# Two gated graph layers: layer norm by VectorE's statistics instructions, another order of the last row's gates, one buffer for the gates' input and a ring of eleven loads

### Which function is being tuned?

```python
def _layernorm(x, axis=-1, eps=1e-05):
    m = jnp.mean(x, axis=axis, keepdims=True)
    v = jnp.var(x, axis=axis, keepdims=True)
    return (x - m) / jnp.sqrt(v + eps)

def _ggc(x, adj, W, wih, whh, bih, bhh):
    m = adj @ (x @ W)
    gi = m @ wih.T + bih
    gh = x @ whh.T + bhh
    i_r, i_z, i_n = jnp.split(gi, 3, axis=-1)
    h_r, h_z, h_n = jnp.split(gh, 3, axis=-1)
    r = jax.nn.sigmoid(i_r + h_r)
    z = jax.nn.sigmoid(i_z + h_z)
    n = jnp.tanh(i_n + r * h_n)
    return (1.0 - z) * n + z * x

h = jax.nn.relu(_ggc(x, adj, W1, wih1, whh1, bih1, bhh1))
g = jax.nn.relu(_ggc(h, adj, W2, wih2, whh2, bih2, bhh2))
return _layernorm(x + g)
```

### What was edited?

Four things change. The layer norm's mean and variance come from VectorE's `bn_stats` on each of the eight groups of 64 features and `bn_aggr` on each result, in a step of its own (`STATS`) behind `NORM`; GpSimd no longer squares, and it only centres, takes the power and scales. In the model that orders the steps, `STATS`, `CENTER`, `ROOT` and `NEXT_X` give way to a step that becomes ready within a given time. The last row's gates are multiplied in the order r, z, n, and the steps that read them follow it. The gates' input has one buffer and not two, so its writers wait for the gates of the row before. The ring has eleven slots.

```diff
--- before.py
+++ after.py
@@ -18,7 +18,7 @@
 NQ = 4
 JH = KT // 2
 EPS = 1e-5
-RING = 10
+RING = 11
 
 
 ROWS = [(0, (0,)), (0, (1,))] + [(q, (0, 1)) for q in range(1, NB)]
@@ -48,11 +48,14 @@
 
 PASSES, LOAD, X_LOAD, LANDING, HANDOVER = 0.43, 2.49, 0.8, 2.0, 0.08
 LENGTH = dict(ODD=1.2, SAVE=1.3, V=1.3, SIG_R=0.7, SIG_Z=1.4, TANH=0.75, RELU=0.65, SPREAD=3.4,
-              FLUSH=2.9, CLOSE=2.9, OPEN=1.4, SUM=1.4, PRE=1.5, MIX=1.45, NORM=1.4, VAR=0.9, LAST=4.6,
-              NEXT_X=0.8, KEEP_V=1.3, CENTER=2.5, ROOT=4.0, GATES=2.85, TURN=0.75)
+              FLUSH=2.9, CLOSE=2.9, OPEN=1.4, SUM=1.4, PRE=1.5, MIX=1.45, NORM=0.75, STATS=2.1, LAST=2.8,
+              NEXT_X=0.8, KEEP_V=1.3, CENTER=1.1, ROOT=4.0, GATES=2.85, TURN=0.75)
 ENGINE = dict(GATES="PE", TURN="PE", ODD="ACT", V="ACT", SIG_R="ACT", SIG_Z="ACT", TANH="ACT", RELU="ACT", SPREAD="DVE",
-              SAVE="DVE", FLUSH="DVE", CLOSE="DVE", OPEN="DVE", SUM="DVE", PRE="DVE", MIX="DVE", NORM="DVE",
-              VAR="DVE", LAST="DVE", NEXT_X="POOL", KEEP_V="POOL", CENTER="POOL", ROOT="POOL")
+              SAVE="DVE", FLUSH="DVE", CLOSE="DVE", OPEN="DVE", SUM="DVE", PRE="DVE", MIX="DVE", NORM="DVE", STATS="DVE",
+              LAST="DVE", NEXT_X="POOL", KEEP_V="POOL", CENTER="POOL", ROOT="POOL")
+
+
+CAN_WAIT = dict(STATS=1.3, CENTER=0.8, ROOT=0.8, NEXT_X=0.5)
 
 
 
@@ -192,31 +195,32 @@
                 *([(("SAVE", g.q + 1),)] if g.kind != "L" else []))
     for row in rows:
         i, l1 = row.index, row.layer == 0
-        two = [(("GATES", i - 2),)] if i > 1 else []
+        freed = [(("GATES", i - 1),)] if i else []
 
         def one(name):
             return [((name, i - 1),)] if i and (name, i - 1) in needs else []
 
         if l1:
             if looked_ahead(row.q):
-                add("OPEN", row, unit_end(row.open_end), *two, *one("OPEN"))
+                add("OPEN", row, unit_end(row.open_end), *freed, *one("OPEN"))
             else:
-                add("ODD", row, unit_end(row.open_end), *two)
+                add("ODD", row, unit_end(row.open_end), *freed)
                 add("OPEN", row, (("ODD", i), -0.6), *one("OPEN"))
             if i:
                 add("SAVE", row, unit_end(row.end), *one("SAVE"))
                 add("SUM", row, unit_end(row.end), (("OPEN", i),), *one("SUM"))
-            add("V", row, *two, *one("V"), *([(("NEXT_X", i - 1), 2.0)] if row.q else []))
+            add("V", row, *freed, *one("V"), *([(("NEXT_X", i - 1), 2.0)] if row.q else []))
         else:
-            add("CLOSE", row, unit_end(row.end), *two, *one("CLOSE"), *([(("FLUSH", groups[row.group - 1].index),)]
+            add("CLOSE", row, unit_end(row.end), *freed, *one("CLOSE"), *([(("FLUSH", groups[row.group - 1].index),)]
                 if not groups[row.group - 1].closing else []))
-            add("V", row, *two, (("RELU", row.q + 1),), *one("V"))
+            add("V", row, *freed, (("RELU", row.q + 1),), *one("V"))
         summed = ("CLOSE", i) if row.layer else ("SUM" if i else "OPEN", i)
         flushed = [(("FLUSH", g.index),) for g in groups if l1 and g.pair in ("rz", "n") and g.last < row.end]
         add("GATES", row, (summed,), (("V", i),), *flushed, *one("SIG_Z"), *one("PRE"), *one("GATES"))
+        z_before_n = 0.95 if row is rows[-1] else 0.0
         add("SIG_R", row, (("GATES", i), -1.85), *one("PRE"), *one("SIG_R"))
-        add("PRE", row, (("GATES", i), -0.95), (("SIG_R", i),), *one("TANH"), *one("PRE"))
-        add("SIG_Z", row, (("GATES", i),), *one("MIX"), *one("SIG_Z"))
+        add("PRE", row, (("GATES", i), z_before_n - 0.95), (("SIG_R", i),), *one("TANH"), *one("PRE"))
+        add("SIG_Z", row, (("GATES", i), -z_before_n), *one("MIX"), *one("SIG_Z"))
         add("KEEP_V", row, (("SIG_Z", i), -0.7), *one("KEEP_V"))
         add("TANH", row, (("PRE", i),), *one("MIX"), *one("TANH"))
         add("MIX", row, (("TANH", i),), (("KEEP_V", i), -0.7), *one("MIX"),
@@ -229,12 +233,12 @@
         else:
             add("TURN", row, (("MIX", i),), *one("TURN"))
             add("NORM", row, (("TURN", i),), *one("NORM"))
+            add("STATS", row, (("NORM", i),), *one("STATS"))
             if row is rows[-1]:
-                add("LAST", row, (("NORM", i),))
+                add("LAST", row, (("STATS", i),))
             else:
-                add("CENTER", row, (("NORM", i),), *one("CENTER"))
-                add("VAR", row, (("CENTER", i),), *one("VAR"))
-                add("ROOT", row, (("VAR", i),), *one("ROOT"))
+                add("CENTER", row, (("STATS", i),), *one("CENTER"))
+                add("ROOT", row, (("CENTER", i),), *one("ROOT"))
 
 
     for u in units:
@@ -293,7 +297,7 @@
         if step[0] == "GATES" and turned:
             if ("NORM", N1 + turned - 1) not in end:
                 return None
-            at = max(at, end["NORM", N1 + turned - 1] - 2.5)
+            at = max(at, end["NORM", N1 + turned - 1] - 1.9)
         if step[0] == "TURN":
             if ("SIG_Z", gated - 1) not in end:
                 return None
@@ -310,9 +314,11 @@
             at = can_go(step)
             if at is not None:
                 at = max(at, free[ENGINE[step[0]]])
-                if best is None or (at, 0) < best[:2]:
-                    best = (at, 0, step)
+                later = at + CAN_WAIT.get(step[0], 0.0)
+                if best is None or (later, 0) < best[:2]:
+                    best = (later, 0, step)
         at, _, step = best
+        at -= CAN_WAIT.get(step[0], 0.0)
         if step[0] == "unit":
             end[step] = free["PE"] = at + PASSES * len(products(units[n]))
             n += 1
@@ -351,7 +357,7 @@
 
         h_keep = sb("h_keep", [P, NB, HALF])
         x_keep = sb("x_keep", [P, HALF])
-        gate_in = sb("gate_in", [P, 2, CH])
+        gate_in = sb("gate_in", [P, CH])
         closing = sb("closing", [P, HALF])
         r_gate = sb("r_gate", [P, HALF])
         z_gate = sb("z_gate", [P, HALF])
@@ -359,7 +365,9 @@
         new = sb("new", [P, HALF])
         z_less = sb("z_less", [P, HALF])
         fresh = sb("fresh", [P, HALF])
-        stats = sb("stats", [P, NB, 4, KT])
+        moments = sb("moments", [P, 2, KT, 6])
+        stats = sb("stats", [P, NB, KT, 2])
+        root = sb("root", [P, NB, KT])
         minus_half = sb("minus_half", [P, KT])
         w_gate = sb("w_gate", [P, 2, 3 * D])
         bias = sb("bias", [P, 2, 6])
...
@@ -497,21 +501,21 @@
 
             def move_odd(row):
                 act.wait_ge(unit_used, row.open_end)
-                if row.index > 1:
-                    act.wait_ge(gates_ready, 3 * (row.index - 1))
+                if row.index:
+                    act.wait_ge(gates_ready, 3 * row.index)
                 for h in row.halves:
-                    act.activation(gate_in[0:D, row.index % 2, cols(h)], open_acc[h][D:P, :], ACT.Copy).then_inc(odd_kept, 1)
+                    act.activation(gate_in[0:D, cols(h)], open_acc[h][D:P, :], ACT.Copy).then_inc(odd_kept, 1)
 
             def copy_v(row):
-                if row.index > 1:
-                    act.wait_ge(gates_ready, 3 * (row.index - 1))
+                if row.index:
+                    act.wait_ge(gates_ready, 3 * row.index)
                 if row.layer:
                     act.wait_ge(h_ready, row.q + 2)
                 else:
                     act.wait_ge(x_keep_loaded, 16 * (row.q + 1))
                 source = h_keep[:, row.q, :] if row.layer else x_keep[:, :]
                 for h in row.halves:
-                    done = act.activation(gate_in[D:P, row.index % 2, cols(h)], source[own(h), :], ACT.Copy)
+                    done = act.activation(gate_in[D:P, cols(h)], source[own(h), :], ACT.Copy)
                 done.then_inc(v_copied, 1)
 
             def sigmoid_r(row):
@@ -524,7 +528,7 @@
                                bias=bias_sum[lanes(row), row.layer, 0:1]).then_inc(r_ready, 1)
 
             def sigmoid_z(row):
-                act.wait_ge(gates_ready, 3 * row.index + 3)
+                act.wait_ge(gates_ready, 3 * row.index + (2 if row is rows[-1] else 3))
                 if row.index:
                     act.wait_ge(new_ready, row.index)
                 act.activation(z_gate[lanes(row), :], z_acc[lanes(row), :], ACT.Sigmoid,
...
@@ -657,12 +661,12 @@
                     if h:
                         then_next(ins)
                 for h in range(2):
-                    ins = dve.tensor_tensor(gate_in[0:D, row.index % 2, cols(h)], pairs[g.pair][h][own(1 - h), :],
+                    ins = dve.tensor_tensor(gate_in[0:D, cols(h)], pairs[g.pair][h][own(1 - h), :],
                                             closing[own(h), :], ALU.add)
                 ins.then_inc(group_summed, 1)
 
             def pre_tanh(row):
-                dve.wait_ge(gates_ready, 3 * row.index + 2)
+                dve.wait_ge(gates_ready, 3 * row.index + (3 if row is rows[-1] else 2))
                 dve.wait_ge(r_ready, row.index + 1)
```

(87 more changed lines are left out.)

### What does the profiler show before the change?

How to read it: one execution, slowest core, us unless ns; L and a number is a source line. 1 busy time by engine, 2 the same in 40 slices (tenths; PEclk the granted TensorE clock), 3 DMA queues, 4 the chain that set the end, 5 groups by cost and what they waited for, 6 DMA issues and landing times.

```text
span 986.0 us, 10525 instructions
## 1 busy us (share of the span) xinstructions
PE 946.0 (96%) x4388; PEld 318.4 (32%) x4388; DVE 247.0 (25%) x434; ACT 74.7 (8%) x116; POOL 74.9 (8%) x86
## 2 busy tenths in 40 slices
PE   6689999999999999999999999999999999999993
PEld 1223433333333333333333333333333333333331
DVE  0022242114122311312310124011340121436366
ACT  1020020001000100100100001000110000112131
POOL 2000000000000000000000000000000000017345
PEclk9999999999999999999999999999999999999997
DMA  9999999999999999999979999999989999999980
GB/s 363 421 421 420 421 420 421 421 421 420 421 421 421 419 421 420 420 391 423 420 316 382 392 421 420 411 401 422 421 341 384 393 421 421 421 421 421 422 355 32
DMA packets 55757, 393.09 MB, mean 399 GB/s; under 512 B 6400, under 2 KB 6432, under 8 KB 8608
## 3 DMA queue, kind: packets, MB, share of 16 engines
q1 hardware_dynamic: 54288, 388.26, 95.6%
q0 software_dynamic: 1424, 4.17, 1.1%
HBM read 390.31 MB, written 2.10 MB: 398 GB/s over the span
## 4 chain that ended last, share of the span: by engine, by line
PE 81%; DMA 16%; DVE 1%; issue 1%; POOL 1%; SPq 0%; POOLq 0%; ACT 0%
PE shared_acc L860 34%; PE open_acc L860 22%; DMA ring<-adj_t 16%; PE ni_acc L860 5%; PE r_acc L860 5%; PE z_acc L860 5%; PE nh_acc L860 5%; PE ni_acc L890 2%; PE z_acc L896 2%; PE r_acc L887 1%; DVE hr L694 0%; PE z_acc L911 0%; DVE part L585 0%; POOL stats L797 0%; POOLq L335 0%
## 5 line engine op out<-in xcount | busy, mean ns | idle before, releaser
L860 PE MATMUL shared_acc<-ring,hr 128*64 128x512 f32 x936 | 367.5, 593 | 0.8 <-DMA ring<-adj_t 0.8
L860 PE MATMUL shared_acc<-ring,xr 128*64 128x512 f32 x744 | 323.8, 592 | 1.6 <-DMA ring<-adj_t 1.6
L860 PE MATMUL open_acc<-ring,xr 128*64 128x512 f32 x896 | 209.2, 601 | 17.9 <-DMA ring<-adj_t 17.9
L860 PEld LDWEIGHTS shared_acc<-ring,xr 128*64 128x64 f32 x744 | 101.7, 137 | 203.0 <-issue 203.0
L860 PEld LDWEIGHTS shared_acc<-ring,hr 128*64 128x64 f32 x936 | 115.2, 137 | 36.6 <-issue 36.6
L860 PEld LDWEIGHTS open_acc<-ring,xr 128*64 128x64 f32 x896 | 68.7, 138 | 148.0 <-issue 147.9
L780 POOL TENSOR_TENSOR z_gate<-z_gate,x_keep 128x512 f32<-128x512 f32 (+1 forms) x9 | 11.4, 1268 | 817.5 <-ACT z_gate L530 817.5
L523 ACT ACTIVATE r_gate<-r_acc,bias_sum 128x512 f32<-128x512 f32 (+1 forms) x17 | 11.7, 687 | 643.7 <-PE r_acc L887 643.7
L860 PE MATMUL r_acc<-ring,hr 128*64 128x512 f32 x184 | 60.0, 592 | 0.0
L860 PE MATMUL z_acc<-ring,hr 128*64 128x512 f32 x184 | 60.0, 592 | 0.0
L860 PE MATMUL open_acc<-held,xr 128*64 128x512 f32 x248 | 56.5, 594 | 3.0 <-DMA held<-adj_t 2.9
(11 more groups left out here) (98 smaller groups left out, 574.1 us busy)
## 6 DMA issues: line engine op xcount, KB each, us to landing
ring<-adj_t SPq DMA_DIRECT2D x337, 1024.0 KB, 17.8
held<-adj_t SPq DMA_DIRECT2D x31, 1024.0 KB, 17.0
xr<-x_rows SPq DMA_DIRECT2D x8, 256.0 KB, 17.7
x_keep<-x_pack POOLq DMA_DIRECT2D x8, 256.0 KB, 6.8
out<-part POOLq DMA_DIRECT2D x7, 256.0 KB, 6.4
out<-part SPq DMA_DIRECT2D x1, 256.0 KB, 2.1
part<-wih_t POOLq DMA_DIRECT2D x2, 48.0 KB, 5.9
w_gate<-whh_t POOLq DMA_DIRECT2D x2, 48.0 KB, 6.1
```

Source lines behind the costliest of these rows:

```text
L860: done = pe.matmul(pairs[pair][h][own(to), :], (hr if by_h else xr)[:, u.chunk, j, :], tile_of(u, t, h), start=(u.n, at) in sum_begins, st ...
```

### How fast was the old version?

| what | value |
|---|---|
| median of 3 runs | 987.13 us (985.97 to 987.38) |
| the profiled execution | 987.82 us, its span 986.0 us |
| PE (TensorE matmul) busy | 946.0 us, 96% |
| DVE (VectorE) busy | 247.0 us, 25% |
| ACT (ScalarE) busy | 74.7 us, 8% |
| POOL (GpSimd) busy | 74.9 us, 8% |
| transfers | 393.09 MB, mean 399 GB/s, 421 in most slices |

### What did the forecast say?

The prediction took TensorE to bound the kernel, busy 946.0 of 986.0 us. Its terms, -1.3 + 0.35 - 0.8 = -1.75 us, gave 985.3 us, range 984.0 to 986.9.

### Faster or slower?

Run time stayed within half a per cent, down by 0.21%.

In 14 paired executions of each, the changed kernel took 984.38 us (983.34 to 985.21) and the kernel before 986.24 us (985.24 to 988.23): 1.86 us less, ratio 0.9979 with a 95% interval of 0.9972 to 0.9986. The profiled execution took 984.89 us with a span of 982.8 us, against 987.82 and 986.0 us. Engine busy times are nearly the same, but for GpSimd's, which fell from 74.9 to 65.9 us; what changed is when TensorE stood still and how long the last row took.

The account below looks back on a forecast made before the run.

Parts of the forecast that it names:

- The first: TensorE's two waits for ring loads after 400 us: an eleventh slot removes both, -1.3 us.
- The third: Last row, from last sum to power: sixteen small operations and an addition take an estimated 2.5 us, not 3.3; -0.8 us.
- The ring's term: After 400 us, one more 1 MB load ahead, about 2.5 us of transfer, covers waits of 0.5 and 0.8 us: -1.3 us.
- The last gates' order: Behind the last product, n last leaves two VectorE operations and the tanh, ending at 974.7 instead of 974.33 us: +0.35 us.
- The statistics: Last row's layer norm, last sum to power: 3.3 us become an estimated 2.5, subtraction beside the power; -0.8 us.
- The forecast's lower bound of 1.7 us: Last row's sixteen small operations and addition: time claimed if only the elements count; 3.4 us if none overlap.
- The single gates' buffer: Gates' input between rows: one buffer costs nothing, since about 7 us lie between one row's gates and the next.
- The strongest way to be slower: GpSimd's new order delays the last mix some 3 us; 989.3 us if statistics save nothing; chance of slower overall 0.07.

### Why was the prediction right?

The forecast was 985.3 us from a kernel at 987.13, a gain of 1.75 us; measured were 984.38 us against 986.24, a gain of 1.86. The sum was right: TensorE no longer waits for the ring's loads late in the kernel, and the chain behind the last product is shorter. Two of the three terms were right for reasons that were partly wrong. The first added up idle times from one execution, which is not what the waits cost in that execution nor what they cost in the mean, and the two errors offset each other. The third held two more that cancelled. That the total came out so close is in part luck. (The three terms give 985.38 us, so 985.3 is a slip of rounding.) The forecast gave 0.50 to a change within 0.2% and 0.43 to a gain beyond it; measured is 0.21%, with an interval of 0.14 to 0.28%.

**The main cause is the eleventh ring slot.** With ten slots, TensorE ran dry in three of four traces at two places after 400 us, near 575 and 872 us, where a long run of parts needs less time on TensorE (1.72 us each) than in transfer (2.48 us each) and lives on the loads that stand ready. The cost of the two places is read from the distances between the starts of the same instruction, the sigmoid of the gate r, in successive rows. Four traces with ten slots show them costing 2.33, 1.36, 1.74 and 0.06 us; in all five traces with eleven slots they cost nothing, within 0.02 us; one trace with nine slots shows 5.35 us. Up to the sixth row the slots make no difference: its sigmoid of r starts between 482.60 and 483.13 us in all ten traces. In time, run together, the changed kernel stood at 0.9982 of the kernel before (0.9973 to 0.9991), with ten slots put back at 0.9999 (0.9991 to 1.0008), with nine at 1.0052 (1.0036 to 1.0067). That makes the slot worth 0.17%, about 1.7 us, in the changed kernel; among executions with like mean granted clocks it is 1.35 us (0.991 to 0.993) and 1.60 us (0.994 and 0.995). Put alone with the single gates' buffer into the kernel before, it gave 0.9 us in the mean (ratio 0.9990, 0.9981 to 0.9999). So its size is known as 0.9 to 1.7 us, of a gain of 1.86. It takes away the long executions: with ten slots a series of executions spreads over 2.9 to 3.7 us, with eleven over 1.6 to 2.2 us, and the shortest ones with ten slots, 983.27 us in one series, are about as short as those with eleven, 983.13 us.

**The ring's term, forecast at 1.3 us.** The mechanism was right, and the size was off in two ways. The forecast was that an eleventh load ahead removes both waits, which it does. It added the idle time that the list of waits shows. But a wait also costs the overlap of the products before and behind it, 0.22 us each time (eight products take 1.94 us after a wait and 1.72 us in a stream), and a gap inside a longer run of products is not listed: 1.3 us in the list were 2.33 us in the kernel's progress. Against that, the forecast took one profiled execution for all, and that one had the largest waits of the four. How long TensorE waits differs from execution to execution; the mean is 1.4 us by the four traces, and 0.9 to 1.7 us by the times.

**The last gates' order, forecast to cost 0.35 us.** In the last row TensorE now multiplies by the gates' weights in the order r, z, n and not r, n, z. The residual sum with x of the last row starts 0.29 us later after the row's closing sum than before (12.50 against 12.21 us), as said. But it does not follow that the old order would be better in the new kernel. With r, n, z put back, the tail, which is the time from the start of the last row's closing sum to the end, grew by 0.55 us. In that kernel's trace the statistics of the row before have moved, and GpSimd's centring collides with the last row's mix: 1.42 us for a VectorE operation of 0.69, and 1.56 us for a GpSimd operation of 1.04. The collision was not isolated by a run of its own, and the times do not separate the two orders.

**The statistics, forecast to save 0.8 us.** From the last row's sum with x to its last scaling the kernel saved 5.78 - 4.94 = 0.84 us. The parts were other than forecast. Sixteen statistics instructions and the addition take 2.0 us, not the estimated 2.5. (The forecast's lower bound of 1.7 us does not come out of the durations that it starts from: 0.69 us for 512 elements and 0.17 to 0.21 us each for the 48 and the 8 others make some 1.1 us.) Each `bn_stats` on 64 elements takes 0.14 us and each `bn_aggr` 0.08 us of VectorE when they follow one another. So the power starts 1.27 us sooner. But the subtraction of the mean on VectorE, forecast to be free beside the power on GpSimd, slows the power from 1.67 to 2.03 us; with the subtraction moved behind it, the power took 1.67 us again. The subtraction is still better there: moved behind the power, the chain from the sum with x to the last scaling was 5.24 us, 0.30 us longer.

The Trainium skill, page "SBUF — State Buffer", section "Who interferes with whom", says that a VectorE instruction with two SBUF inputs contends with a GpSimd instruction that reads SBUF. Both slowdowns above are of that kind, 0.36 and 0.73 us. In the same section the Trainium skill calls the shared pair an exclusive lock. Here the subtraction began first (977.29 us) and kept its 0.68 us; the power began at 977.48 us, 0.49 us before the subtraction's end, and took 0.36 us more than alone.

**The single gates' buffer, forecast to cost nothing.** With the buffer and the slot alone in the kernel before, the distances between rows were those of all kernels with eleven slots and the tail 21.13 us against 21.21. It cost nothing that can be seen.

**The strongest way to be slower** was said to be that GpSimd would do the power and scaling of the row before the last, row 15, ahead of the last row's product with z. In the trace that product (969.29 us) came first, then row 15's centring, power and scaling (to 974.37 us), all before the last power at 977.48 us.

All parts but the ring together shortened the tail by some 0.5 us: with ten slots put back the tail was 20.72 and 20.67 us, against 21.21 and 21.26 in the kernel before. In time this is not shown: the ratios to the kernel before were 0.9996 and 0.9999, with intervals that hold 1.

### What carries over to other kernels?

A ring that drains only now and then shows in one trace as a wait of half a microsecond or as nothing; look at the distances between fixed points in two or three traces and at the spread of the times, and take a slot away to see how near the edge it is. Price a wait by the progress it costs and not by the idle time listed. An operation moved beside another engine's is not free by that alone: here it cost the other 0.36 us and was still worth it. An order that looks worse in its own chain may be the better one for what it keeps apart. And where the times fall into groups, compare executions at like granted clocks before comparing medians.

### What did the runs show of the hardware that was not expected?

The granted TensorE clock in the last row's gates differs from execution to execution of the same program. In each trace TensorE stands idle for 2.2 to 2.3 us before them, while VectorE makes the closing sum. In seven of the ten traces the granted clock then falls to 0.50, that is 1.2 GHz, while the gates run, and the changed kernel's tail is 20.63 us; in three it stays at 1.00, 2.4 GHz, through all of them, and the changed kernel's tail is 18.97 us. The difference of 1.7 us is as large as the whole gain. The times of the changed kernel fall into two groups by the same amount, 983.13 to 983.56 us and 984.93 to 985.28 us in one series. The mean granted clock of each execution goes with them: 0.994 or 0.995 in the five faster ones, 0.991 to 0.993 in the six slower ones. In the first series of fourteen it was 0.994 or 0.995 in six of the seven faster ones, 0.993 in the other, and 0.991 to 0.993 in the seven slower ones. Where in the kernel the clock fell is shown only for the executions that have a trace. The Trainium skill, page "TensorE: Matmul & The Clock Gate", section "Part 1: The HAM clock gate", says that a gate halves the clock when the engine has been less busy; the traces agree on the two levels, and in this kernel the same idle time was followed by either.

The clock also fell to 0.50 between 12 and 17 us in four of the ten traces, and near 54 us in a fifth. Neither shows in the progress: the sigmoid of the first row started between 58.2 and 59.5 us in all ten, at 58.20 us in a trace where the clock had fallen early and at 58.84 us in one where it had not. It came latest, at 59.54 us, in the trace with the fall near 54 us, but there the second row's sigmoid, at 134.03 us, was within the 133.74 to 134.31 us of the others.
